# Writing out a slot loop and regrouping TensorE's attention and transpose work in a fused cross-attention and FFN block

## The chip, the cores and the metric

One core of a Trainium2 chip (trn2) runs the whole block as one program. The metric is the device time in microseconds (us) of that core. The kernel before took 517.38 us, the median of three runs (517.34 to 517.93). The profiled execution took 517.03 us, of which the span from the first to the last instruction is 514.8 us.

## What is computed

The block has 64 sequences of 64 tokens with 256 features, a cross-attention with 32 heads of 8 features, and a gated FFN with 1024 hidden units. Weights are transposed on the host; all the rest is on the core. The reference, cut to what matters:

```python
def xattn(x, context, Wq, Wk, Wv):
    q = x @ Wq.T; k_raw = context @ Wk.T; v_raw = context @ Wv.T
    q = q.reshape(b, n, 32, 8).transpose(0, 2, 1, 3)
    kv = concatenate([k_raw, v_raw], -1).reshape(b, m, 32, 8, 2)
    k, v = kv[..., 0].transpose(0, 2, 1, 3), kv[..., 1].transpose(0, 2, 1, 3)
    q, k = rmsnorm(q), rmsnorm(k)
    attn = softmax(einsum('bhnd,bhmd->bhnm', q, k) * 8 ** -0.5)
    return einsum('bhnm,bhmd->bhnd', attn, v).transpose(0, 2, 1, 3).reshape(b, n, 256)

def ffn(x, w_gate, w_up, w_down):
    return (silu(x @ w_gate.T) * (x @ w_up.T)) @ w_down.T

x = x + tanh(g_xattn[0]) * xattn(layernorm(x), ctx, Wq, Wk, Wv)
x = x + tanh(g_ffn[0]) * ffn(layernorm(x), w_gate, w_up, w_down)
```

## The kernel before

**Tiles.** Two sequences make a pair: 128 tokens, one per partition. There are 32 pairs (`PAIRS`), in 8 groups of 4 (`GROUP`); the FFN works on a group of 512 tokens at once. Each projection and FFN product is three fp32r matmuls (high by high, high by low, low by high; `product`, L316 to L321), so every operand is split by ScalarE (high part) and VectorE or GpSimd (the rest).

**Slots.** Work is pipelined by hand over 40 slots. Slot s is given to each engine by its own `emit(s)`, as a fixed list. In slot s TensorE does, in this order: the q and k projection of pair s-1 (12 matmuls), the second round of attention times v for pair s-3 (`attend(.., 1)`, 32 small matmuls in column tiles of 32, L387), the transposes of the second layer norm's output of pair s-4 (`y_transposes`, L405), the v projection of pair s-1 (6 matmuls), FFN piece 0, the transposes of the attention output of pair s-3 (`out_transposes`, L397), the transposes of the inputs of pair s (`transposes`, L329 and L332), the first round of scores of pair s-2 (L372), FFN pieces 1 and 2, the second round of scores, the first round of attention times v of pair s-2, and FFN pieces 3 to 5. An FFN piece (`FFN_PIECES`) is a gate or up product over 512 tokens (G or U, 6 matmuls of 512 columns) or half a down product (D, 12 matmuls of 256 columns). Slots repeat in fours by q: piece 0 is a G for q = 0 and 1, and a D for q = 2 and 3.

**Loop.** `slots(eng, emit)` emits slots 0 to 7 one by one, slots 8 to 31 as a hardware loop `Fori` with a body of 8 slots that runs three times, and slots 32 to 39 one by one. TensorE, ScalarE, VectorE and GpSimd each have that loop; in it a wait compares a semaphore with a register. SyncE (the queue of the loads and of the DMA transposes) is written out for all 34 slots.

**Other engines' order.** ScalarE, in slot s: `squares` (L507), `take_oT` (L526: copies the attention product of pair s-3 out of PSUM, so that `out_transposes` can read it), `y_hi` (L511), `take_v` (L501: four copies of v out of PSUM), the tanh of piece 0 if it is a G (L537), `t_hi` (L491), the exponentials (L487), and more. VectorE has `y_lo` (L696) behind `first_norm` (L616), then its part of piece 0, `inverses` (L664), `normalize`, `residual`, `t_lo` (L622) and, behind GpSimd's Newton steps for pair s-1 (L804 to L811), `qk_norm` (L644). GpSimd starts each slot with the variance and inverse root for `first_norm` (L791, L796).

**What shares memory.** v and the input transposes share bank 3, so `transposes(s)` waits for `take_v(s-1)`. The y transposes share bank 7 with half of the scores, so the first scores wait for `y_lo` of the same slot. `vz` holds v for the attention product in 2 buffers; `take_v` waits until `attend` of two pairs earlier is done. VectorE clears `vz` and `kz` at the start (L724 to L729), and ScalarE starts its slots when these are done.

Of the kernel before, what the change touches and what calls it, by code (L numbers as in the profile page):

```python
# [26 lines left out]
VW = 2 * HD  # L27
KROW = 4 * HD
# [15 lines left out]
class Step:  # L44
# [8 lines left out]
    def __init__(self, turn, half, q, looped):  # L53
        self.turn, self.half, self.q, self.looped = turn, half, q, looped
        self.grp = turn * 2 + half

    def back(self, n):

        place = GROUP * self.half + self.q - n
        turns, place = divmod(place, 2 * GROUP)  # L60
        return Step(self.turn + turns if turns else self.turn, place // GROUP, place % GROUP, self.looped)

    def exists(self):

        return self.looped or 0 <= GROUP * self.grp + self.q < PAIRS
# [14 lines left out]

    def ring(self, n):
        return (GROUP * self.half + self.q) % n

    def pieces(self):

        out = []
        for piece in FFN_PIECES[self.q]:
            back = 2 if piece[0] == "D" else 1
            ok = self.looped or 0 <= self.grp - back < GROUPS
            out.append(piece if ok else None)  # L90
        return out


def slots(eng, emit):

    two_groups = [(half, q) for half in range(2) for q in range(GROUP)]
    for half, q in two_groups:
        emit(Step(0, half, q, False))
    with eng.Fori(1, GROUPS // 2) as turn:
        for half, q in two_groups:  # L100
            emit(Step(turn, half, q, True))
    for half, q in two_groups[:GROUP + 4]:
        emit(Step(GROUPS // 2, half, q, False))
# [8 lines left out]
FIRST = Step(0, 0, 0, False)  # L112


def is_first(s):
    return not s.looped and (s.grp, s.q) == (0, 0)
# [5 lines left out]
def filling(s):  # L122
    return not s.looped and 0 <= GROUP * s.grp + s.q < FILL_PAIRS


def feeding(s):
    return s.looped or GROUP * s.grp + s.q >= GROUP + 3
# [8 lines left out]
def flamingo_block(nc, x, ctx_in, g_attn, g_ffn, w_qkv, w_up, w_down, out):  # L136
# [8 lines left out]
    with stack:  # L145
# [38 lines left out]
        vz_flat = sb("vz", [P, 2 * HEADS // 2 * 2 * 2 * VW])  # L184
        vz = vz_flat[:, :].rearrange("p (u t b a c) -> p u t b a c", u=2, b=2, a=2, c=VW)
# [63 lines left out]
        def split_in_slot(s):  # L249

            if s.looped or s.grp > 0 or not 1 <= s.q <= 3:
                return []
            return [QKV_PIECES + 2 * s.q - 2, QKV_PIECES + 2 * s.q - 1]
# [5 lines left out]
        def _(sp):  # L259
# [38 lines left out]
            load_pair(Step(0, 0, 0, False))  # L298
            load_weights(0)
            load_weights(1)  # L300
            for q in range(1, GROUP):
                load_pair(Step(0, 0, q, False))
# [4 lines left out]
            for i in range(PAIRS + 2):  # L307
                group, q = divmod(i, GROUP)
                emit(Step(group // 2, group % 2, q, False))
# [3 lines left out]
        def _(pe):  # L313
# [22 lines left out]
            def project(s, part):  # L336

                if not s.looped:
                    pe.wait_ge(S["w_lo"], QKV_PIECES)
# [35 lines left out]
            def attend(s, r):  # L375
# [5 lines left out]
                for k in range(TPR // 2):  # L381
                    for b in range(2):
                        for j in range(4):
                            tt, u = 2 * k + j // 2, j % 2
                            t = 2 * (TPR * r + tt) + u
                            col = (TPR // 2 * r + k) * P + b * SEQ
                            last = mm(o_ps[32 * j:32 * j + 32, col:col + SEQ],  # L387
                                      vz[:, s.ring(2), t, b, :, :].rearrange("p a c -> p (a c)"),
                                      p32[:, r, u, tt * P + b * SEQ:tt * P + (b + 1) * SEQ], start=True, stop=True)
# [19 lines left out]
            def ffn_piece(s, i):  # L409
# [3 lines left out]
                if piece[0] == "D":  # L413
                    _, j, part = piece
                    if (j, part) == (0, 0):
                        pe.wait_ge(S["gt_done"], s.group_count(CH, 1))
                        if not s.looped:
                            pe.wait_ge(S["w_lo"], len(pieces))
# [13 lines left out]
                if c == 0 and not up:  # L432
                    pe.wait_ge(S["yT_hi_done"], s.group_count(GROUP, 0))
                    pe.wait_ge(S["yT_lo_done"], s.group_count(GROUP, 0))
                    if not s.looped:
# [3 lines left out]
                if n < 3:  # L439
                    wait(pe, S["out_ready"], s.group_count(GROUP, 2, n + 2) if s.looped or s.grp > 1 else 0)  # L440
# [30 lines left out]
            slots(pe, emit)  # L471
# [3 lines left out]
        def _(act):  # L475
# [18 lines left out]
            def take_v(s):  # L494

                act.wait_ge(S["v_done"], s.done())
                wait(act, S["pv_done"], s.done(2, ROUNDS))
                for b in range(2):
                    heads = v_ps[SEQ * b:SEQ * (b + 1), :].rearrange("p (t a d) -> p t a d", a=2, d=HD)
                    for a in range(2):  # L500
                        last = nc.scalar.activation(vz[SEQ * a:SEQ * (a + 1), s.ring(2), :, b, a, 0:HD], heads[:, :, a, :],  # L501
                                                    ACT.Copy)
# [40 lines left out]
            def store_out(s):  # L543

                if s.looped or s.grp >= 2:
                    if s.q == 1:
                        last = not s.looped and s.grp - 2 == GROUPS - 1
# [39 lines left out]
            slots(act, emit)  # L587
# [4 lines left out]
        def _(dve):  # L592
# [181 lines left out]
            slots(dve, emit)  # L774
# [3 lines left out]
        def _(pool):  # L778
# [65 lines left out]
            slots(pool, emit)  # L844
# [26 lines left out]
```

## Time and profile before

| | |
|---|---|
| median of three runs | 517.38 us |
| profiled execution | 517.03 us |
| span of the profile | 514.8 us |
| TensorE matmul busy | 471.9 us (92%) |
| VectorE, ScalarE, GpSimd busy | 345.6, 265.9, 302.7 us |
| mean granted TensorE clock | 0.96 of full speed |
| DMA engines busy, mean | about 40% |

Times in rows are microseconds from the span's start. PE is TensorE, PEld its weight loads, DVE VectorE, ACT ScalarE, POOL GpSimd. A row of the timeline gives start, duration, engine, line, operation, out<-in, shape and count; a bracket says how long the engine sat idle before it and what ended that. Matmuls overlap, so a start to start distance says what one costs, and the duration printed says when its result is there.

### The profile page before, as it was taken

How to read it: one execution, taken by the hardware profiler on the slowest of the kernel's cores; microseconds unless marked ns; L12 is line 12 of the kernel's file. 1: busy time of each engine (PE TensorE's matmuls, PEld its weight loads, DVE VectorE, ACT ScalarE, POOL GpSimd, SP SyncE). 2: the span in 40 equal slices, each digit the busy share in tenths (PEclk: the TensorE clock that was granted, in tenths of full speed). 3: DMA queues.
4: the chain of work that ended last, by engine and by line, in shares of the span. 5: the costliest groups of instructions: out<-in, count | busy, mean ns of one | idle time of the engine just before them, and what ended most of it. 6: DMA issues, size and time to landing. Idle time of an engine off the chain costs nothing.

```text
span 514.8 us, 14538 instructions
## 1 busy us (share of the span) xinstructions
PE 471.9 (92%) x5504; PEld 403.5 (78%) x5504; DVE 345.6 (67%) x783; ACT 265.9 (52%) x586; POOL 302.7 (59%) x649
## 2 busy tenths in 40 slices
PE   4476669999999999899999999899999999999997
PEld 3354557888988897788988898688988898869887
DVE  5657666788568867488578866588578866654441
ACT  3456455666456535566366545466366545642340
POOL 1555755687567765487567765577567765642340
PEclk9967787999999999899999999899999999999999
DMA  7267454446474436235464335245464334340101
GB/s 224 46 157 168 94 92 84 83 76 81 74 124 83 83 68 111 54 64 81 84 124 83 71 72 117 43 74 83 84 124 82 65 72 95 55 49 1 41 1 41
DMA packets 117131, 42.58 MB, mean 83 GB/s; under 512 B 102992, under 2 KB 116304, under 8 KB 117072
## 3 DMA queue, kind: packets, MB, share of 16 engines
q1 hardware_dynamic: 112800, 37.50, 39.5%
q10 hardware_dynamic: 4272, 4.20, 2.6%
q8 instruction: 48, 0.79, 0.7%
q14 instruction: 11, 0.09, 0.1%
HBM read 12.32 MB, written 4.19 MB: 32 GB/s over the span
## 4 chain that ended last, share of the span: by engine, by line
PE 83%; DVE 5%; issue 4%; POOL 3%; ACT 3%; DMA 2%; SPq 1%; POOLq 0%; ACTq 0%; DVEq 0%
PE bank L319 23%; PE bank L320 21%; PE bank L321 21%; PE bank L387 7%; PE bank L372 4%; PE bank L397 2%; PE bank L405 2%; PE bank L329 1%; PE bank L332 1%; DVE wup_lo L599 1%; DMA kT<-kz 1%; POOL nt L804 1%; POOL rqk L811 1%; POOL nt L806 1%; ACT p L487 1%
## 5 line engine op out<-in xcount | busy, mean ns | idle before, releaser
L826 POOL TENSOR_TENSOR h_lo<-hb,h_hi 128x512 fp32r<-128x512 f32 x64 | 82.6, 1293 | 52.9 <-ACT h_hi L541 52.7
L319 PE MATMUL bank<-yT_hi,wup_hi 128*128 128x512 f32 x256 | 105.2, 411 | 0.0
L320 PE MATMUL bank<-yT_lo,wup_hi 128*128 128x512 f32 x256 | 101.3, 396 | 0.0
L321 PE MATMUL bank<-yT_hi,wup_lo 128*128 128x512 f32 x256 | 101.2, 395 | 0.0
L817 POOL TENSOR_TENSOR kz<-qk,kz 128x256 f16<-128x256 f32 x64 | 48.9, 782 | 51.4 <-ACT kz L520 51.4
L319 PE MATMUL bank<-wdn_hi,h_hi 128*128 128x256 f32 x256 | 74.3, 290 | 0.1
L487 ACT ACTIVATE p<-bank 128x512 f32<-128x512 f32 x128 | 69.0, 594 | 8.0 <-PE bank L372 7.9
L321 PE MATMUL bank<-wdn_hi,h_lo 128*128 128x256 f32 x256 | 72.1, 282 | 0.0
L320 PE MATMUL bank<-wdn_lo,h_hi 128*128 128x256 f32 x256 | 71.9, 281 | 0.0
L319 PE MATMUL bank<-wqkv_hi,tT_hi 128*128 128x256 f32 x192 | 62.5, 326 | 8.3 <-issue 4.6
L541 ACT ACTIVATE h_hi<-hb 128x512 fp32r<-128x512 f32 x64 | 40.2, 628 | 53.2 <-DVE hb L720 53.2
L715 DVE SCALAR_TENSOR_TENSOR hb<-hb,bank 128x512 f32<-128x512 f32 x64 | 43.8, 684 | 30.2 <-ACT hb L537 30.1
L537 ACT ACTIVATE hb<-bank 128x512 f32<-128x512 f32 x64 | 37.9, 592 | 41.7 <-PE bank L321 41.6
L320 PE MATMUL bank<-wqkv_lo,tT_hi 128*128 128x256 f32 x192 | 58.4, 304 | 0.0
L321 PE MATMUL bank<-wqkv_hi,tT_lo 128*128 128x256 f32 x192 | 58.2, 303 | 0.0
L319 PEld LDWEIGHTS bank<-yT_hi,wup_hi 128*128 128x128 f32 x256 | 48.2, 188 | 11.8
L321 PEld LDWEIGHTS bank<-yT_hi,wup_lo 128*128 128x128 f32 x256 | 48.1, 188 | 11.6
L320 PEld LDWEIGHTS bank<-yT_lo,wup_hi 128*128 128x128 f32 x256 | 48.2, 188 | 9.0
L319 PEld LDWEIGHTS bank<-wqkv_hi,tT_hi 128*128 128x128 f32 x192 | 41.0, 214 | 11.6 <-issue 8.2
L319 PEld LDWEIGHTS bank<-wdn_hi,h_hi 128*128 128x128 f32 x256 | 48.3, 189 | 1.9 <-DVE hb L715 0.5
L804 POOL TENSOR_TENSOR nt<-half_ms,rqk 128x64 f32<-128x64 f32 x96 | 33.6, 350 | 26.0 <-DVE rqk L638 21.0
L720 DVE TENSOR_TENSOR hb<-hb,bank 128x512 f32<-128x512 f32 x64 | 43.9, 685 | 7.4 <-PE bank L321 2.3
(69 smaller groups left out, 963.3 us busy)
## 6 DMA issues: line engine op xcount, KB each, us to landing
xbuf<-x SPq DMA_DIRECT2D x32, 128.0 KB, 2.1
cbuf<-ctx_in SPq DMA_DIRECT2D x32, 128.0 KB, 2.2
out<-obuf ACTq DMA_DIRECT2D x7, 512.0 KB, 3.2
stage<-w_up SPq DMA_DIRECT2D x4, 512.0 KB, 4.8
kT<-kz SPq DMA_TRANSPOSE x64, 4.5
stage<-w_down SPq DMA_DIRECT2D x2, 512.0 KB, 5.3
stage<-w_qkv SPq DMA_DIRECT2D x2, 384.0 KB, 3.3
qT<-q SPq DMA_TRANSPOSE x32, 3.3
```

Source lines behind the costliest of these rows:

```text
L319: mm(o, lh, rh, start=first, stop=False)
L320: mm(o, lh, rl, start=False, stop=False)
L321: return mm(o, ll, rh, start=False, stop=last)
L387: last = mm(o_ps[32 * j:32 * j + 32, col:col + SEQ], vz[:, s.ring(2), t, b, :, :].rearrange("p a c -> p (a c)"), p32[:, r, u, tt * P + b * ...
L487: nc.scalar.activation(p32[:, r, u, :], s_ps[u][:, :], ACT.Exp, scale=SCALE).then_inc(S["p_done"], 1)
L537: nc.scalar.activation(hb[:, c % 3, :], ffn_bank(piece)[:, :], ACT.Tanh, scale=0.5).then_inc(S["tanh_done"], 1)
L541: nc.scalar.activation(h_hi[:, c, :], hb[:, c % 3, :], ACT.Copy).then_inc(S["h_hi_done"], 1)
L715: v.scalar_tensor_tensor(out=buf, in0=buf, scalar=1.0, in1=ffn_bank(piece)[:, :], op0=ALU.add, op1=ALU.mult).then_inc(S["gt_done"], 1)
L720: v.tensor_tensor(buf, buf, ffn_bank(piece)[:, :], ALU.mult).then_inc(S["h_done"], 1)
L804: g.tensor_tensor(nt[:, :], half_ms[:, :], rqk[:, :], ALU.mult).then_inc(S["nt1"], 1)
L817: last = g.tensor_tensor(kz_rows(1, a), k32(a), kz_rows(0, a), ALU.subtract)
L826: g.tensor_tensor(h_lo[:, c, :], hb[:, c % 3, :], h_hi[:, c, :].bitcast(F32), ALU.subtract).then_inc(S["h_lo_done"], 1)
```

## The change

All engines are now written out slot by slot; no step is looped and every wait is on a constant. `attend(.., 1)` and `y_transposes` move behind the v projection and piece 0 on TensorE, in one block with the input transposes and the output transposes; `transposes(s)` now stands ahead of `out_transposes`. ScalarE's list follows: `take_v` and the tanh of piece 0 first, then `y_hi` and `take_oT`. `vz` gets three buffers. The order of VectorE, GpSimd and SyncE is as it was. The diff, cut to its core:

```diff
+V_RING = 3
-def slots(eng, emit):
-    two_groups = [(half, q) for half in range(2) for q in range(GROUP)]
-    for half, q in two_groups:
-        emit(Step(0, half, q, False))
-    with eng.Fori(1, GROUPS // 2) as turn:
-        for half, q in two_groups:
-            emit(Step(turn, half, q, True))
-    for half, q in two_groups[:GROUP + 4]:
-        emit(Step(GROUPS // 2, half, q, False))
+def slots(emit):
+    for i in range(PAIRS + 2 * GROUP):
+        group, q = divmod(i, GROUP)
+        emit(Step(group // 2, group % 2, q))
...
-        vz_flat = sb("vz", [P, 2 * HEADS // 2 * 2 * 2 * VW])
-        vz = vz_flat[:, :].rearrange("p (u t b a c) -> p u t b a c", u=2, b=2, a=2, c=VW)
+        vz_flat = sb("vz", [P, V_RING * HEADS // 2 * 2 * 2 * VW])
+        vz = vz_flat[:, :].rearrange("p (u t b a c) -> p u t b a c", u=V_RING, b=2, a=2, c=VW)
...
             def emit(s):                     # tensor
                 run(project, s.back(1), "qk")
-                run(attend, s.back(3), 1)
-                run(y_transposes, s.back(4))
                 run(project, s.back(1), "v")
                 ffn_piece(s.back(2), 0)
+                run(y_transposes, s.back(4))
+                run(attend, s.back(3), 1)
+                run(transposes, s)
                 run(out_transposes, s.back(3))
-                run(transposes, s)
                 run(scores, s.back(2), 0)
...
             def take_v(s):
                 act.wait_ge(S["v_done"], s.done())
-                wait(act, S["pv_done"], s.done(2, ROUNDS))
+                wait(act, S["pv_done"], s.done(V_RING, ROUNDS))
...
             def emit(s):                     # scalar
                 run(squares, s.back(1))
-                run(take_oT, s.back(3))
-                run(y_hi, s.back(4))
                 run(take_v, s.back(1))
                 ffn_event(s.back(2), 0)
+                run(y_hi, s.back(4))
+                run(take_oT, s.back(3))
                 if not is_first(s):
                     run(t_hi, s)
```

The rest of the diff takes `looped` out of `Step`, `split_in_slot`, `store_out` and of TensorE's waits on weights, which are now issued only in the slots that first need them.

## Rows read from the trace of the kernel before

**Rows 1.** Part 1 of the page: busy time, share of the span, instructions.
```profile
PE   471.9 (92%) x5504; PEld 403.5 (78%) x5504; DVE 345.6 (67%) x783; ACT 265.9 (52%) x586; POOL 302.7 (59%) x649
```
**Rows 2.** Part 4 of the page: the chain that ended last, by engine.
```profile
PE 83%; DVE 5%; issue 4%; POOL 3%; ACT 3%; DMA 2%; SPq 1%; POOLq 0%; ACTq 0%; DVEq 0%
```
**Rows 3.** Timeline, TensorE, from the last q/k matmul of slot 20.
```profile
266.67 0.28 PE L321 MATMUL bank<-wqkv_hi,tT_lo 128*128 128x256 f32 x1
266.88 0.65 PE L387 MATMUL bank<-p,vz 128*32 128x64 f32 x32
267.46 0.44 PE L405 MATMUL bank<-ident,yn 128*128 128x128 f32 x2
267.66 0.36 PE L319 MATMUL bank<-wqkv_hi,tT_hi 128*128 128x256 f32 x1
267.86 0.28 PE L320 MATMUL bank<-wqkv_lo,tT_hi 128*128 128x256 f32 x1
267.98 0.28 PE L321 MATMUL bank<-wqkv_hi,tT_lo 128*128 128x256 f32 x1
```
**Rows 4.** Timeline, TensorE, from the last matmul of slot 20's piece 0.
```profile
269.61 0.39 PE L321 MATMUL bank<-yT_hi,wup_lo 128*128 128x512 f32 x1
269.84 0.60 PE L397 MATMUL bank<-ident,oT 128*128 128x128 f32 x4
270.28 0.38 PE L329 MATMUL bank<-ident,xn 128*128 128x128 f32 x2
270.50 0.38 PE L332 MATMUL bank<-ident,cbuf 128*128 128x128 f32 x2
270.81 0.41 PE L372 MATMUL bank<-qT,kT 64*128 64x64 f16 x16
```
**Rows 5.** Timeline, ScalarE, slot 20.
```profile
267.60 0.60 ACT L526 ACTIVATE oT<-bank 128x512 f32<-128x512 f32 x1
268.09 0.38 ACT L511 ACTIVATE yT_hi<-bank 128x256 fp32r<-128x256 f32 x1
...
270.04 0.60 ACT L537 ACTIVATE hb<-bank 128x512 f32<-128x512 f32 x1 [0.28 <-PE bank L321]
```
**Rows 6.** Timeline, all engines, slots 7 and 33.
```profile
80.67 1.08 PE L387 MATMUL bank<-p,vz 128*32 128x64 f32 x32
81.82 0.60 ACT L526 ACTIVATE oT<-bank 128x512 f32<-128x512 f32 x1 [0.44 <-PE bank L387]
...
453.61 0.58 ACT L526 ACTIVATE oT<-bank 128x512 f32<-128x512 f32 x1
...
454.24 0.66 PE L397 MATMUL bank<-ident,oT 128*128 128x128 f32 x4
```
**Rows 7.** Timeline, TensorE: first scores of slots 15, 16, 19; first matmul of slot 16.
```profile
196.53 0.41 PE L372 MATMUL bank<-qT,kT 64*128 64x64 f16 x16
...
207.64 0.39 PE L319 MATMUL bank<-wqkv_hi,tT_hi 128*128 128x256 f32 x1 [2.35 <-issue]
...
214.65 0.41 PE L372 MATMUL bank<-qT,kT 64*128 64x64 f16 x16
...
256.78 0.41 PE L372 MATMUL bank<-qT,kT 64*128 64x64 f16 x16
```
**Rows 8.** Timeline, start: VectorE's clearing of vz, ScalarE's first squares.
```profile
8.50 1.76 DVE L724 MEMSET vz<- 128x2048 f32 x1 [0.38 <-issue]
...
11.98 0.60 ACT L507 ACTIVATE sq<-bank 128x512 f32<-128x512 f32 x1 [2.84 <-DVE kz L729]
```
**Rows 9.** Timeline, slot 22: VectorE's first norm, the weight load behind it.
```profile
297.96 0.41 DVE L616 TENSOR_SCALAR xn<-xbuf,mv,rstd 128x256 f32<-128x256 f32 x1 [0.51 <-POOL rstd L796]
...
298.43 0.20 PEld L329 LDWEIGHTS bank<-ident,xn 128*128 128x128 f32 x2 [0.22 <-DVE xn L616]
```
**Rows 10.** Timeline, VectorE's `qk_norm` in slot 5; TensorE's first scores in slot 33.
```profile
64.58 0.69 DVE L644 TENSOR_TENSOR qk<-bank,rqk 128x512 f32<-128x512 f32 x1 [0.95 <-POOL rqk L811]
...
455.96 0.41 PE L372 MATMUL bank<-qT,kT 64*128 64x64 f16 x16 [1.06 <-DMA kT<-kz]
```

More of the change, by code:

```diff
@@ L44, with __init__ @@
 class Step:
-    def __init__(self, turn, half, q, looped):
-        self.turn, self.half, self.q, self.looped = turn, half, q, looped
+    def __init__(self, turn, half, q):
+        self.turn, self.half, self.q = turn, half, q
         self.grp = turn * 2 + half
@@ L60, in back @@
         turns, place = divmod(place, 2 * GROUP)
-        return Step(self.turn + turns if turns else self.turn, place // GROUP, place % GROUP, self.looped)
+        return Step(self.turn + turns, place // GROUP, place % GROUP)
     def exists(self):
-        return self.looped or 0 <= GROUP * self.grp + self.q < PAIRS
+        return 0 <= GROUP * self.grp + self.q < PAIRS
     def done(self, back=0, per=1):
@@ L109, in run @@
         work(pair, *more)
-FIRST = Step(0, 0, 0, False)
+FIRST = Step(0, 0, 0)
 def is_first(s):
-    return not s.looped and (s.grp, s.q) == (0, 0)
+    return (s.grp, s.q) == (0, 0)
 FILL_PAIRS = 6
 def filling(s):
-    return not s.looped and 0 <= GROUP * s.grp + s.q < FILL_PAIRS
+    return 0 <= GROUP * s.grp + s.q < FILL_PAIRS
 def feeding(s):
-    return s.looped or GROUP * s.grp + s.q >= GROUP + 3
+    return GROUP * s.grp + s.q >= GROUP + 3
 def wait(eng, sem, value):
@@ L249, in split_in_slot @@
         def split_in_slot(s):
-            if s.looped or s.grp > 0 or not 1 <= s.q <= 3:
+            if s.grp > 0 or not 1 <= s.q <= 3:
                 return []
@@ L336, in project @@
             def project(s, part):
-                if not s.looped:
+                if is_first(s):
                     pe.wait_ge(S["w_lo"], QKV_PIECES)
@@ L416, in ffn_piece @@
                         pe.wait_ge(S["gt_done"], s.group_count(CH, 1))
-                        if not s.looped:
+                        if s.grp == 2:
                             pe.wait_ge(S["w_lo"], len(pieces))
@@ L434, in ffn_piece @@
                     pe.wait_ge(S["yT_lo_done"], s.group_count(GROUP, 0))
-                    if not s.looped:
+                    if s.grp == 1:
                         pe.wait_ge(S["w_lo"], UP_PIECES)
@@ L439, in ffn_piece @@
                 if n < 3:
-                    wait(pe, S["out_ready"], s.group_count(GROUP, 2, n + 2) if s.looped or s.grp > 1 else 0)
+                    wait(pe, S["out_ready"], s.group_count(GROUP, 2, n + 2) if s.grp > 1 else 0)
                 elif up:
@@ L469, in emit @@
                 ffn_piece(s.back(2), 5)
-            slots(pe, emit)
+            slots(emit)
         @block.scalar
@@ L543, in store_out @@
             def store_out(s):
-                if s.looped or s.grp >= 2:
+                if s.grp >= 2:
                     if s.q == 1:
-                        last = not s.looped and s.grp - 2 == GROUPS - 1
+                        last = s.grp - 2 == GROUPS - 1
                         for j in range(GROUP) if last else (None,):
@@ L586, in _ @@
             act.wait_ge(S["kz_zeroed"], 1)
-            slots(act, emit)
+            slots(emit)
             act.wait_ge(S["out_stored"], 16 * (GROUPS - 1 + GROUP))
@@ L773, in _ @@
             zero_and_halve_gate()
-            slots(dve, emit)
+            slots(emit)
         @block.gpsimd
@@ L842, in emit @@
                 h_rest(s.back(2), 5)
-            slots(pool, emit)
+            slots(emit)
 def kernel(x, ctx_2048, g_xattn, g_ffn, L0_xattn_Wq, L0_xattn_Wk, L0_xattn_Wv,
```

14 lines of the change are left out of this document (8 added, 6 removed).

## The prediction, made before the changed kernel was run

> **What bounds the kernel now.** I read the page's busy shares first: TensorE is busy 92% of the span [rows 1] and holds 83% of the chain that ended last [rows 2]. So I went on to its timeline. In slots 8 to 31 its work is back to back: slot 20 has no idle time between its last q/k matmul and its first scores [rows 3, 4], and first scores follow each other by about 14.03 us (256.78 to 270.81) [rows 4, 7]. There, every tenth added to TensorE's list or to a wait in it is a tenth of the total. Three places differ. In slots 1 to 7 the time goes by a chain through VectorE, GpSimd's Newton steps and the DMA transposes, and TensorE waits. At the start of slots 16 and 24 TensorE idles for "issue". In slot 33 it waits for the k transposes [rows 10].
>
> **The loop.** The reader should see in [rows 7] that slot 16, the first of the loop's second pass, starts behind 2.35 us of idle time that no other engine ended, and that the scores of slots 15 and 16 lie 18.12 us apart where 14.03 is usual: 4.09 us. The idle is 2.35 of it; the rest is slower matmuls behind it, at a lower granted clock. The other place, slot 24, has 2.27 us idle and 18.04 us, so 4.01. Neither the entry to the loop (slot 8) nor its exit (slot 32) shows such a gap, and the written-out slots 32 to 39 run without one. So the gap belongs to the jump back, there are two jumps, and writing the slots out takes off 4.09 + 4.01 = **8.1 us**. Bounds: at least the idle itself, 4.6; at most 8.1. I take 8.1, since the slow matmuls stand directly behind the idle. Register waits I cost at nothing: slots 31 and 32 show the same distances on either side of the loop's exit.
>
> A rule speaks against this term. The Trainium skill (Advanced Engine Details and Errata, Control Flow Timing) puts an unconditional branch at about 51 ns. By it the two jumps would be worth 0.1 us together, and the sum below would end 8 us higher.
>
> **The moved block.** What does it take out? In [rows 3] the step from the last q/k matmul to the attention product is 0.21 instead of 0.117, and the first v matmul behind the y transposes takes 0.20 to the next instead of 0.12: some 0.09 + 0.08 for changes of kind. What does it put in? One change from the y transposes to the attention product, which I price as the step from the input transposes to the scores, 0.31 for two transposes with the change against 0.22 without [rows 4]: 0.09. So the matmul work alone gets shorter by 0.08 a slot.
>
> But a cover is lost. `out_transposes` needs ScalarE's copy `take_oT` of the product that `attend` has just made. Before, the y transposes, the v projection and piece 0 lay between (267.46 to 269.84, 2.4 us [rows 3, 4]) and hid it. Now only the four input transposes lie between, 0.44. The distances, from the start of the last q/k matmul (266.67, with scores 4.14 later [rows 3, 4]):
> - v starts at 0.12, takes 6 x 0.117 = 0.70; piece 0, a G, 6 x 0.233 = 1.40; y transposes with the change 0.31; `attend` starts at 2.53.
> - its result is there 0.65 later [rows 3]; ScalarE starts 0.07 after that (80.67 + 1.08 = 81.75 to 81.82 [rows 6]): 3.25.
> - the copy takes 0.60, and TensorE starts 0.05 behind it (453.61 + 0.58 = 454.19 to 454.24 [rows 6]): 3.90.
> - four transposes, 0.44, with 0.06 for a weight load that nothing hides (0.66 against 0.60 [rows 4, 6]) and 0.09 for the change to the scores: 4.49.
>
> So scores start 4.49 instead of 4.14 behind the last q/k matmul: **0.35 us more**, of which TensorE sits idle about 0.3 ahead of L397. A D piece gives the same difference. Behind the scores the list is unchanged.
>
> Is ScalarE free for it? In a G slot the tanh starts at the last G matmul + 0.43 (269.61 to 270.04 [rows 4, 5]), so at 2.42; it takes 0.60, and the next operation starts 0.11 before its end (267.60 + 0.60 against 268.09 [rows 5]): `y_hi` at 2.91. That takes 0.38, so `take_oT` could start at 3.18, against 3.25 needed. It just fits. `take_v` now comes right behind the squares, is done before piece 0 is, and waits for no one with three buffers. `y_lo` follows `y_hi` and ends at about 3.8, ahead of the scores that share its bank. VectorE's `inverses` moves 0.7 later in D slots, where `qk_norm` waits for Newton longer than that; the slots' cross-engine chain stays as long.
>
> For the inputs, q = 2 slots had a wait of about 0.2 for `xn` [rows 9], which waits for GpSimd's inverse root, late by a backlog that grows from q = 0 to q = 2. Slots that are 0.35 longer take most of it away, and the input transposes, half a microsecond earlier, then find `xn` ready; so this wait goes. The 24 slots 8 to 31 give 24 x 0.35 - 6 x 0.19 = **+7.2 us**. Bounds: from 0, if some cover is found that I miss, to 24 x 0.65 = 15.6, if ScalarE is late by 0.3 each time.
>
> **Third v buffer.** It lengthens the clearing of `vz` from 2048 to 3072 columns: 1.76 x 0.5 = 0.88, with 0.05 for the ones. ScalarE's first squares wait for the clearing that follows (2.84 us, releaser kz [rows 8]) and the Newton chain of the fill starts from the squares, so all of it is on the path: **+0.9 us** (bounds 0 and 1.0). SBUF room costs nothing.
>
> **Fill and end.** In slots 3 to 7 `out_transposes` comes 0.7 to 2 us later, but VectorE waits for Newton ahead of `qk_norm`, at least the 0.95 of slot 5 [rows 10], and that hides nearly all: +0.1 (0 to 1). In slots 32 to 34 there are no input transposes, so nothing covers the copy: 0.35 + 0.44 = 0.8 each. The wait of 1.06 for k [rows 10] takes up most of the first two (+0.2 stays); slot 34 pays 0.8: **+1.0**. No DMA is moved on SyncE's queue or past another; what more code is fetched runs beside the work, as in the slots that were written out before.
>
> **The sum.** -8.1 + 7.2 + 0.9 + 0.1 + 1.0 = +1.1 to +1.2 us on the profiled 517.03, so 518.2. The median of the runs lies 0.35 above the profiled one, so I forecast **518.6 us**. With +-0.05 a slot its own range is 517.3 to 519.9. A measurement of this kernel can tell about 0.2% (1.0 us) from no change, so this forecast lies on that border.
>
> **Rivals.**
> - *Faster: the regrouping saves more than it exposes.* If a change of kind costs nothing where both neighbours are fp32 (transposes to attention product and back), 0.09 on entry goes, and if the copy's latency seen in isolated slots is shorter in dense ones by as much, 0.18 x 24 = 4.3 us: **514.3**. For it: the two y transposes behind `attend` take 0.20, no more than elsewhere [rows 3]. Against: the step from transposes to scores does pay 0.09 [rows 4]. The Trainium skill (TensorEngine Tiling (Array Packing), Key Properties) says that a change of tiling mode drains the array; the attention product in column tiles of 32 still stands between full-size transposes, so by it no change of mode is saved.
> - *Clearly slower: ScalarE becomes the bound in the block.* The margin ahead of `take_oT` in G slots is 0.07. It decides from there: if tanh or `y_hi` runs 0.3 later (a `take_v` held by late squares, as the backlog does at q = 1 and 2), the copy and all behind it move by 0.3. In 12 G slots that is 3.6 us: **522.2**.
> - *The code does not run straight.* If the written-out slots still pay the two stops for fetched code somewhere, the 8.1 comes back: **526.7**. Against: the slots already written out show none. The Trainium skill (Advanced Engine Details and Errata, ISA Cache) gives each engine's instruction cache two lines of 256 instructions. The idle at the jump back fits that [rows 7]; that a straight run is fetched in time is what the written-out slots show.
>
> **Chances.** Forecast 0.50, split 0.27 slower and 0.23 same; faster rival 0.20 (0.17 faster, 0.03 same); ScalarE rival 0.20; code rival 0.07; 0.03 for others. So faster 0.19, same 0.26, slower 0.55. The range leaves out the code rival and the ends of the other two: 514.8 to 522.
>
> **What would show it.** Right: no "issue" idle at slots 16 and 24; TensorE's L397 idle about 0.3 us in each steady slot, ended by ScalarE L526, some 7 us in all; first scores 14.35 us apart; slot 22's wait for `xn` gone; the first squares 0.9 later; L526 starting 0.07 behind `attend`. Wrong: L526 later than that with ScalarE busy ahead of it (second rival); first scores below 14.25 apart (first rival); new "issue" idles at regular distances (third).

## The result and the profile after

The changed kernel took 522.36 us, the median of five runs (520.04 to 522.55), against 517.38 (517.34 to 519.64) for the kernel before: a ratio of 1.0074, interval 1.0044 to 1.0103. So it is slower, as forecast, but by 5.0 us between the medians, or 3.8 us by the ratio (2.3 to 5.3), where +1.2 was forecast. The median lies 0.36 us above the top of the range; the ratio times 517.38 gives 521.2, inside it. The profiled execution took 521.32 us, with a span of 519.5 and a mean granted TensorE clock of 0.97.

Where the time lies, by the start of the q/k projection of slots 8 and 32 in the two profiles, and the end of the span:

| stretch | before | after | difference | forecast |
|---|---|---|---|---|
| start to slot 8 | 92.68 | 96.89 | +4.21 | +1.0 |
| slots 8 to 31 | 345.53 | 344.73 | -0.80 | -0.9 |
| slot 32 to the end | 76.59 | 77.88 | +1.29 | +1.0 |

Two of three stretches came out near what was worked out; the surprise is the fill. First part 1 and the chain of part 4 of the page, which answer to [rows 1, 2]:

```profile
PE 474.8 (91%) x5504; PEld 401.5 (77%) x5504; DVE 349.2 (67%) x783; ACT 271.5 (52%) x586; POOL 304.3 (59%) x649
...
PE 80%; ACT 9%; DVE 4%; issue 3%; POOL 3%; DMA 1%; POOLq 0%; SPq 0%; ACTq 0%; DVEq 0%
```

ScalarE's share of the chain goes from 3% to 9%: the copy of the attention product is now on it. "issue" falls from 4% to 3%.

The block of slot 20 after, the timeline of TensorE from the last q/k matmul; it answers to [rows 3, 4]:

```profile
270.57 0.28 PE L320 MATMUL bank<-wqkv_hi,tT_lo 128*128 128x256 f32 x1
270.69 0.28 PE L318 MATMUL bank<-wqkv_hi,tT_hi 128*128 128x256 f32 x1
...
272.79 0.38 PE L404 MATMUL bank<-ident,yn 128*128 128x128 f32 x2
273.10 0.65 PE L386 MATMUL bank<-p,vz 128*32 128x64 f32 x32
273.68 0.44 PE L328 MATMUL bank<-ident,xn 128*128 128x128 f32 x2
273.95 0.38 PE L331 MATMUL bank<-ident,cbuf 128*128 128x128 f32 x2
274.47 0.66 PE L396 MATMUL bank<-ident,oT 128*128 128x128 f32 x4
275.06 0.41 PE L371 MATMUL bank<-qT,kT 64*128 64x64 f16 x16
```

and ScalarE's timeline beside it, which answers to [rows 5]:

```profile
272.98 0.60 ACT L536 ACTIVATE hb<-bank 128x512 f32<-128x512 f32 x1 [0.28 <-PE bank L320]
273.48 0.38 ACT L510 ACTIVATE yT_hi<-bank 128x256 fp32r<-128x256 f32 x1
273.82 0.60 ACT L525 ACTIVATE oT<-bank 128x512 f32<-128x512 f32 x1
```

Counted from 270.57: `attend` starts at 2.53, the copy at 3.25, `out_transposes` at 3.90 and the scores at 4.49. Each is the distance of the prediction to 0.01 us. The copy starts 0.07 behind the end of the attention product (273.10 + 0.65 = 273.75 to 273.82), so ScalarE isn't late: `y_hi` started at 2.91, as worked out.

The waits view (engine, line and releaser; us in total, times, longest) says the same of the whole run. After:

```profile
PEld bank L396 <- ACT oT L525: 12.6, 30, 0.9
...
PE bank L396 <- ACT oT L525: 2.6, 5, 0.7
```

and of the kernel before, beside [rows 6]:

```profile
PE bank L319 <- issue: 4.6, 2, 2.3
...
PEld bank L397 <- ACT oT L526: 0.9, 2, 0.5
```

The wait for `oT` comes in 30 slots instead of 2, about 0.4 us each as the weight load sees it; of that the matmuls still in the array cover a part (273.95 + 0.38 = 274.33 to 274.47 leaves 0.14 of bare idle). By starts, two transposes take 0.22 [rows 4], so that `out_transposes` comes 0.30 later than it could (273.95 + 0.22 = 274.17 to 274.47): the 0.3 of the prediction. The two stops for "issue" at the jump back, 4.6 us, have no row after the change. First scores of slots 15 and 16 are one steady slot apart:

```profile
203.25 0.41 PE L371 MATMUL bank<-qT,kT 64*128 64x64 f16 x16
...
217.59 0.41 PE L371 MATMUL bank<-qT,kT 64*128 64x64 f16 x16
```

14.34, against 18.12 in [rows 7]. That much for the steady slots. Two places of the fill differ. The first is the clearing of `vz` and the first squares, which answer to [rows 8]:

```profile
9.34 2.62 DVE L723 MEMSET vz<- 128x3072 f32 x1 [0.59 <-issue]
12.10 0.41 DVE L726 MEMSET vz<- 64x96 f32 x2
12.79 0.91 DVE L728 MEMSET kz<- 128x1024 uint32 x1 [0.28 <-issue]
13.79 0.60 ACT L506 ACTIVATE sq<-bank 128x512 f32<-128x512 f32 x1 [3.62 <-DVE kz L728]
```

The squares come 1.81 us later than the 11.98 before, 0.84 of it because the clearing itself started later (9.34 against 8.50). The second is slot 7, TensorE's first scores:

```profile
88.28 0.41 PE L371 MATMUL bank<-qT,kT 64*128 64x64 f16 x16 [2.42 <-issue]
```

and the same place before:

```profile
85.51 0.41 PE L372 MATMUL bank<-qT,kT 64*128 64x64 f16 x16 [0.37 <-issue]
```

In these windows (start:end, length, busy time and instructions of each engine, granted clock, DMA share, GB/s) the rest of slot 7 behind its first scores stands first, slots 8 to 31 second. After:

```profile
88.30:96.80 8.50, 8.50 (x88) 6.47 (x89) 4.51 (x10) 4.43 (x9) 2.31 (x5) 0.80 0.56 91
96.90:441.60 344.70, 341.59 (x4129) 288.51 (x4128) 253.02 (x577) 197.38 (x432) 227.25 (x480) 1.00 0.45 83
```

and before:

```profile
85.50:92.60 7.10, 7.09 (x88) 5.59 (x89) 5.18 (x11) 4.66 (x10) 3.91 (x10) 1.00 0.38 85
92.70:438.20 345.50, 340.89 (x4129) 292.73 (x4128) 250.49 (x577) 191.86 (x432) 225.83 (x480) 0.99 0.45 83
```

The same 88 matmuls took 8.50 us at a granted clock of 0.80 behind 2.42 us of idle time, and 7.10 at 1.00 behind 0.37: 1.4 us more. The profile puts both waits down to "issue", but the DMA transposes of k tell what they were for. The view of `kT` in these windows, after and then before (durations and starts of the two transposes, then the time from issue to landing):

```profile
L285 SPq DMA_TRANSPOSE kT<-kz x2: 1342/1744/2146, 82.3 to 83.7; - x2
...
DMA to landing us min/median/max: 4.1/4.3/4.5
```

```profile
L286 SPq DMA_TRANSPOSE kT<-kz x2: 1342/1662/1982, 79.6 to 81.0; - x2
...
DMA to landing us min/median/max: 4.1/4.3/4.4
```

The second one lands at 83.7 + 4.5 = 88.2 and at 81.0 + 4.4 = 85.4, and the scores start 0.1 behind it in both kernels. So slot 7 waits for k, and k comes 2.7 later after the change. Over slots 8 to 31 TensorE is 0.7 us busier and yet 0.8 us sooner done.

### The profile page after: what moved, and what is told of

It reads as the page before. It is cut to its first block, busy times and chain, and to the rows that moved or that the text cites. A ratio compares the mean times of both kernels' runs of the same rounds, so it can differ in the third digit from the quotient of the medians.

```text
span 519.5 us, 13760 instructions
## 1 busy us (share of the span) xinstructions
PE 474.8 (91%) x5504; PEld 401.5 (77%) x5504; DVE 349.2 (67%) x783; ACT 271.5 (52%) x586; POOL 304.3 (59%) x649
## 4 chain that ended last, share of the span: by engine, by line
PE 80%; ACT 9%; DVE 4%; issue 3%; POOL 3%; DMA 1%; POOLq 0%; SPq 0%; ACTq 0%; DVEq 0%
PE bank L318 24%; PE bank L320 21%; PE bank L319 21%; PE bank L386 5%; PE bank L371 4%; PE bank L396 4%; ACT oT L525 3%; ACT hb L536 2%; DVE wup_lo L598 1%; ACT yT_hi L510 1%; DMA stage<-w_qkv 1%; ACT p L486 1%; POOL nt L803 1%; ACT vz L500 1%; PE bank L404 1%
## 5 line engine op out<-in xcount | busy, mean ns | idle before, releaser
L318 PE MATMUL bank<-wqkv_hi,tT_hi 128*128 128x256 f32 x192 | 59.7, 311 | 4.3 <-DVE tT_lo L621 4.3
L319 PEld LDWEIGHTS bank<-wdn_lo,h_hi 128*128 128x128 f32 x256 | 48.3, 189 | 0.0
L320 PEld LDWEIGHTS bank<-wdn_hi,h_lo 128*128 128x128 f32 x256 | 48.3, 189 | 0.0
```

Of the source, the lines that this page charges most:

```text
L318: mm(o, lh, rh, start=first, stop=False)
L319: mm(o, lh, rl, start=False, stop=False)
L320: return mm(o, ll, rh, start=False, stop=last)
```

## The experiments

The questions: is the gain of 8 us the loop's; is the loss the uncovered copy; and what made the fill four times as dear as forecast: the new order in it, the third buffer, the clock, or nothing that the change does? All kernels ran in three batches; each batch has its own runs of the kernel before, and the third ran on another chip than the first two. "Q8" is the start of slot 8 in the run's profile, the next column the length of slots 8 to 31.

| run | median us | ratio to before (95%) | Q8 | slots 8 to 31 |
|---|---|---|---|---|
| *batch 1, before 519.06* | | | | |
| written out only | 510.39 | 0.9822 (0.9786 to 0.9858) | 95.60 | 336.98 |
| and third buffer | 511.92 | 0.9849 (0.9813 to 0.9886) | 97.30 | 336.98 |
| new order, but old in the fill | 521.29 | 1.0037 (1.0016 to 1.0058) | 97.14 | 344.52 |
| scores ahead of `out_transposes` | 522.81 | 1.0076 (1.0053 to 1.0098) | 104.23 | 339.00 |
| *batch 2, before 518.68* | | | | |
| changed kernel again | 520.70 | 1.0042 (1.0020 to 1.0064) | 96.67 | 344.51 |
| GpSimd clears the third buffer | 519.53 | 1.0032 (1.0005 to 1.0059) | 94.99 | 344.52 |
| copy twice, new order | 533.49 | 1.0284 (1.0229 to 1.0339) | 97.46 | 356.20 |
| TensorE busy ahead of slot 7's scores | 519.50 | 1.0016 (0.9991 to 1.0040) | 95.04 | 344.71 |
| *batch 3, before 519.34* | | | | |
| only the y transposes moved | 520.93 | 1.0048 (1.0021 to 1.0075) | 96.09 | 345.98 |
| copy twice, old order | 511.39 | 0.9869 (0.9809 to 0.9929) | 96.48 | 336.80 |
| best version | 508.66 | 0.9813 (0.9766 to 0.9859) | 93.54 | 336.96 |
| kernel before again | 520.32 | 1.0014 (0.9982 to 1.0045) | 94.64 | 345.50 |

**Written out only.** The changed kernel with the old order on TensorE and ScalarE and two buffers.

```diff
-V_RING = 3
+V_RING = 2
...
+                run(attend, s.back(3), 1)
+                run(y_transposes, s.back(4))
                 run(project, s.back(1), "v")
                 ffn_piece(s.back(2), 0)
-                run(y_transposes, s.back(4))
-                run(attend, s.back(3), 1)
-                run(transposes, s)
                 run(out_transposes, s.back(3))
+                run(transposes, s)
...
+                run(take_oT, s.back(3))
+                run(y_hi, s.back(4))
                 run(take_v, s.back(1))
                 ffn_event(s.back(2), 0)
-                run(y_hi, s.back(4))
-                run(take_oT, s.back(3))
```

> The changed kernel with the old order of TensorE and ScalarE and two v buffers: only the writing out of the slots is left. My theory (each jump back costs 4.1 us, nothing else in the loop costs): 8.1 us below the kernel before, so about 509.3 us; slots 16 and 24 as long as slots 12 and 20, no slot changed otherwise. Rival (the stop is fetched code, and comes back elsewhere in written-out code): within 2 us of the kernel before, with new idle of TensorE put down to issue.

Slots 8 to 31 are 8.55 us shorter than before (345.53 - 336.98), and slots 16 and 20 take 14.00 and 13.99. First scores on either side of the former jump, in TensorE's timeline of this kernel:

```profile
199.34 0.41 PE L371 MATMUL bank<-qT,kT 64*128 64x64 f16 x16
...
213.37 0.41 PE L371 MATMUL bank<-qT,kT 64*128 64x64 f16 x16
```

14.03 apart instead of 18.12. The edit took away the loop and nothing else of the steady slots, so the loop's price is shown: 8.55 us. The slots around the two jumps hold 8.1 of it; where the rest lies stands further down. It also shows something about the fill. The fill of this kernel does what that of the kernel before does, with the same work in the same order (its slots were written out already), and still slot 8 starts at 95.60 and not at 92.68. A difference of 2.9 us in the fill between two profiles need not come from an edit.

**The third buffer.** The same kernel with `V_RING = 3`.

> As e1_written_out_only, with three v buffers. Theory: the longer clearing of vz puts the first squares and the whole fill 0.93 us later, so 0.9 us over e1_written_out_only, start of slot 8 later by as much, steady slots the same. Rival (the fill takes it in, since its waits are for other things): no difference.

It cost 1.5 us (511.92 - 510.39). The first squares of "written out only" stand first, those with the third buffer second, each from the timeline of its start:

```profile
9.29 1.76 DVE L723 MEMSET vz<- 128x2048 f32 x1 [0.38 <-issue]
...
12.78 0.60 ACT L506 ACTIVATE sq<-bank 128x512 f32<-128x512 f32 x1 [1.41 <-DVE kz L728]
```

```profile
9.51 2.62 DVE L723 MEMSET vz<- 128x3072 f32 x1 [0.59 <-issue]
...
13.96 0.60 ACT L506 ACTIVATE sq<-bank 128x512 f32<-128x512 f32 x1 [3.21 <-DVE kz L728]
```

The clearing and its ones take 0.86 + 0.08 longer, the 0.9 of the prediction. The squares come 1.18 later, 0.22 of it because the clearing started later, and slot 8 comes 1.70 later: 1.01 of that is there at the scores of slot 7 (87.00 and 88.01), and 0.69 is added behind them, where the granted clock was 0.73 instead of 0.80. The steady slots are the same to 0.01 us, so the third buffer is worth nothing in the old order. The start of the clearing at 9.29, against 8.50 [rows 8], is a part of the fill's own variation: nothing ahead of it differs.

**Old order in the fill.** The changed kernel with the old lists of both engines for slots 0 to 7.

```diff
+                if s.pair() < 2 * GROUP:
+                    run(attend, s.back(3), 1)
+                    run(y_transposes, s.back(4))
+                    run(project, s.back(1), "v")
+                    ffn_piece(s.back(2), 0)
+                    run(out_transposes, s.back(3))
+                    run(transposes, s)
+                    run(scores, s.back(2), 0)
+                else:
...
```

> The changed kernel, with the old order in slots 0 to 7 only. Theory A (the 3.2 us that the fill lost beyond the clearing come from the new order: late out_transposes ahead of the scores in slot 4, and a long wait ahead of the scores in slot 7 that leaves a low TensorE clock behind it): slot 8 starts at about 93.7 us and the total falls by about 3 us against the changed kernel. Rival B (they come from where the clock and the weight loads happen to fall in a run): start of slot 8 and total as in the changed kernel, 96 to 97 us and 520 to 522.5 us.

Slot 8 starts at 97.14, where the changed kernel had 96.89 and, run again, 96.67. The medians agree: 2.2 us over the kernel before in this batch, 2.0 for the changed kernel in its own. So the new order costs nothing that can be seen in the fill, and the late `out_transposes` are hidden, as the prediction had it (+0.1). It is a sum of two parts, though: with the old order the scores of slot 7 came 0.6 to 0.8 earlier (0.3 of it from earlier squares), and behind them the stretch to slot 8 took 9.7 us at a granted clock of 0.69, not 8.6 at 0.80.

**Scores ahead of the output transposes.** If the uncovered copy is the loss, covering it with the scores has to bring it back.

```diff
                 run(transposes, s)
-                run(out_transposes, s.back(3))
                 run(scores, s.back(2), 0)
+                run(out_transposes, s.back(3))
```

> The changed kernel with the first scores ahead of out_transposes, so that 0.34 us of scores and two changes of tiling lie over ScalarE's copy as well. Theory (0.35 us of each slot is the exposed copy): TensorE's wait ahead of out_transposes goes from 0.3 us to nothing, steady slots from 14.33 to about 14.0 us, total 7 to 8 us below the changed kernel. Rival (the slot is longer for another reason, such as more changes of kind): slots stay at 14.3 us.

The steady slots went most of the way: 344.73 became 339.00, 5.7 us less, and the wait for `oT` fell from 12.6 us to 0.9. The old order has 336.98, so 2.0 us did not come back, and no run says why. And the total is no better, as slot 8 starts 7.3 us later. The waits view of this kernel:

```profile
DVE rinv L663 <- PE bank L396: 47.5, 32, 5.6
...
PE bank L371 <- DMA kT<-kz: 13.2, 5, 4.0
...
PEld bank L396 <- ACT oT L525: 0.9, 1, 0.9
```

In the fill TensorE's scores wait longer for the DMA transposes of k: 14.0 us, of which 13.2 are put down to the DMA and 0.8 to "issue", against 6.0 in the changed kernel (0.8 and 5.2). Now `out_transposes` is queued behind that wait, and VectorE's list waits for it in turn (`rinv`, 47.5 us against 23.4). That puts the normalisation of the next pair later, and so the next k. The total of this kernel alone would have spoken against the theory; the stretch where it applies speaks for it.

**The changed kernel again**, beside its variants.

> The changed kernel itself, beside the next three on one chip, so that their starts of slot 8 can be compared. Theory (steady slots and the end are fixed, the fill is what varies): slots 8 to 31 take 344.7 us again, slot 8 starts between 95.5 and 98.5 us. Rival (the steady slots vary from run to run): slots 8 to 31 differ by over 0.5 us.

520.70 against 518.68, so +2.0 us (1.0 to 3.3 by the interval of the ratio) where the first comparison had +5.0. Its steady slots take 344.51, its slot 8 starts at 96.67. Between the two comparisons both medians moved towards each other: the kernel before by +1.3, the changed kernel by -1.7.

**GpSimd clears the third buffer**, before its first slot, while it has nothing else to do.

```diff
+            g.memset(vz_flat[:, 2 * VZ_COLS:3 * VZ_COLS], 0.0).then_inc(S["third_zeroed"], 1)
...
-                v.memset(vz_flat[:, :], 0.0).then_inc(S["zeroed"], 1)
+                v.memset(vz_flat[:, 0:2 * VZ_COLS], 0.0).then_inc(S["zeroed"], 1)
```

> The changed kernel, with the third v buffer cleared by GpSimd, which is idle then, instead of VectorE. Theory: the first squares come 0.93 us earlier, and the total falls by 0.9 to 1.8 us against the changed kernel on this chip. Rival (the fill takes the clearing in): no difference.

1.2 us less than the changed kernel (519.53 against 520.70), and slot 8 at 94.99, 1.7 earlier. The start of this kernel, all engines:

```profile
1.82 0.95 POOL L789 MEMSET vz<- 128x1024 f32 x1
...
8.98 1.76 DVE L725 MEMSET vz<- 128x2048 f32 x1 [0.38 <-issue]
...
12.54 0.60 ACT L507 ACTIVATE sq<-bank 128x512 f32<-128x512 f32 x1 [1.67 <-DVE kz L730]
```

The squares come 1.29 earlier than in the changed kernel run again (12.54 against 13.83), and 0.40 of that is the earlier start of the clearing. With the addition of the buffer above (+1.5) the medians give 1.2 to 1.5 us for the third buffer from two sides. In the old order the runs of the two kernels don't overlap (510.2 to 510.6 and 511.4 to 512.4); in the new order they do, so there the size is loose and 0.9 is not ruled out.

**The copy twice, new order and old.** `take_oT` copies the product into a spare tile first, and then into `oT`. In the new order 0.6 us of ScalarE should be paid in each slot, in the old one (written out, two buffers) hidden.

```diff
+                nc.scalar.activation(oT2[:, :], o_ps[:, :], ACT.Copy)
                 nc.scalar.activation(oT[:, :], o_ps[:, :], ACT.Copy).then_inc(S["oT_done"], 1)
```

> The changed kernel with ScalarE's copy of the attention product made twice, once into a spare tile. Theory (nothing covers the copy in the new order): each slot grows by one copy, 0.48 to 0.6 us, so slots 8 to 31 take 356 to 359 us instead of 344.7, and TensorE's wait ahead of out_transposes grows from 0.35 to about 0.85 us. Rival (the copy is covered and the slot is longer by changes of kind): slots 8 to 31 within 1 us of 344.7. In the order before, where 2.4 us lie over it, the same doubling should cost under 1 us.

> The doubled copy of e8_copy_twice_new_order in the old order, written out. Theory (2.4 us lie over the copy): slots 8 to 31 take 337.0 us, under 1 us more. Rival (ScalarE is near its limit, and any more work on it lengthens slots in either order): slots 8 to 31 longer by over 5 us.

New order: 356.20 against 344.51, which is 0.49 us for each of the 24 slots (the 0.60 of the copy less the 0.11 by which two operations of ScalarE overlap). Old order: 336.80 against 336.98, so nothing. The waits view of the new order with the second copy, where TensorE's own rows now show the wait too:

```profile
PEld bank L397 <- ACT oT L527: 26.5, 30, 1.4
...
PE bank L397 <- ACT oT L527: 19.5, 29, 1.2
```

The copy is on the path in the new order, in full, and off it in the old one. With the row-by-row agreement above, the uncovered copy is shown as the loss of the steady slots.

**TensorE kept busy ahead of slot 7's scores.** The changed kernel with nine extra matmuls of 512 columns in the wait of slot 7; their result isn't used.

```diff
+                if s.pair() == 2 * GROUP - 1:
+                    for _ in range(9):
+                        mm(ffn_ps[0][:, :], wup_hi[:, 0, 0:P], wup_hi[:, 0, 0:512], start=True, stop=True)
                 run(scores, s.back(2), 0)
```

> The changed kernel with nine matmuls whose result is not used, of 512 columns, put ahead of the first scores of slot 7, where TensorE waited 2.4 us for the k transposes and ran at a lower granted clock afterwards. Theory (the idle time brings the clock down, and slot 7 pays for it): granted clock 1.0 behind those scores, slot 7 shorter by about 1.4 us, total down by as much. Rival (the low clock behind the scores has another cause): slot 7 as long as before or longer.

The window behind the scores of slot 7 in this kernel, with the columns as above:

```profile
87.90:95.00 7.10, 7.10 (x89) 5.59 (x89) 4.44 (x10) 4.32 (x9) 2.83 (x6) 1.00 0.52 101
```

and in the changed kernel run again in the same batch, without the extra matmuls:

```profile
88.00:96.60 8.60, 8.56 (x88) 6.54 (x89) 4.52 (x10) 4.55 (x9) 3.00 (x7) 0.80 0.53 86
```

The scores start no later (87.9 against 88.0), the clock stays at 1.00, and the stretch takes 7.10 instead of 8.60. The run's median is 1.2 us lower. So the idle time ahead, not the work behind it, takes the clock down, and that costs 1.2 to 1.5 us.

**Only the y transposes moved.** Old order with `y_transposes` behind piece 0 and the input transposes ahead of the output transposes, so that changes of kind and the exposed copy come apart. ScalarE's `y_hi` moves behind `take_v` and the tanh, `take_oT` stays in its old place.

```diff
                 run(attend, s.back(3), 1)
-                run(y_transposes, s.back(4))
                 run(project, s.back(1), "v")
                 ffn_piece(s.back(2), 0)
+                run(y_transposes, s.back(4))
+                run(transposes, s)
                 run(out_transposes, s.back(3))
-                run(transposes, s)
                 run(scores, s.back(2), 0)
```

> Written out, two v buffers, and only y_transposes moved into the block; attend and take_oT stay where they were, so 2.1 us still lie over the copy. Theory (a change of kind costs about 0.08 us a slot, and y_transposes behind attend do not add one of their own): slots 8 to 31 take 337.0 us as in e1_written_out_only, within 0.6 us. Rival (grouping transposes with transposes saves a change of kind): 0.08 us a slot less, 335.0 us.

Missed: 345.98 instead of about 337. The y transposes share bank 7 with half of the scores, and with only the two other sets of transposes between them `y_lo` isn't out of the bank in time. The wait in this kernel's view of waits:

```profile
PE bank L371 <- DVE yT_lo L695: 8.1, 23, 0.9
```

So this run says nothing on the price of a change of kind, which stays unmeasured. It does show a second cover that the block needs: in the changed kernel `attend` stands between the y transposes and the scores and covers `y_hi` and `y_lo`; without it they cost about what the copy does (9.0 us over the old order's 336.98).

**The kernel before again.** Was the fill of its first profile usual?

> The kernel before itself, for a second profile of its fill. Theory (its fill varies from run to run as much as that of the changed kernel): slots 8 to 31 take 345.5 us again, slot 8 starts anywhere from 91.5 to 97 us. Rival (the profile at hand is typical and the changed kernel's fill is slower for a reason in the change): slot 8 starts within 0.7 us of 92.7 us.

No. Slot 8 starts at 94.64 instead of 92.68, and slot 7 looks like that of the changed kernel:

```profile
86.00:94.60 8.60, 8.57 (x88) 6.64 (x89) 4.44 (x10) 4.40 (x9) 3.02 (x7) 0.80 0.50 90
94.70:440.10 345.40, 340.81 (x4129) 292.52 (x4128) 250.55 (x577) 191.94 (x432) 226.53 (x480) 0.99 0.45 82
```

with its first scores in TensorE's timeline:

```profile
86.03 0.41 PE L372 MATMUL bank<-qT,kT 64*128 64x64 f16 x16 [1.94 <-issue]
```

1.94 us of idle time instead of 0.37, and the low clock behind it. The steady slots agree with the first profile to 0.03 us. If all else is constant, the spans of this kernel's runs (513.4 to 519.2) put the start of slot 8 between 91.3 and 97.1. The first profile was near the good end.

The fills of ten profiles side by side, from timelines and windows; the last two columns are the stretch from the scores of slot 7 to slot 8 and the clock granted in it:

| run | first squares | k transposes of slot 7 | scores of slot 7 | idle ahead | to slot 8 | clock |
|---|---|---|---|---|---|---|
| before | 11.98 | 79.60 | 85.51 | 0.37 | 7.17 | 1.00 |
| before again | 12.56 | 80.04 | 86.03 | 1.94 | 8.61 | 0.80 |
| written out only | 12.78 | 80.93 | 87.00 | 2.51 | 8.60 | 0.80 |
| and third buffer | 13.96 | 82.15 | 88.01 | 3.00 | 9.29 | 0.73 |
| old order in the fill | 13.54 | 81.44 | 87.46 | 3.16 | 9.68 | 0.69 |
| changed kernel | 13.79 | 82.28 | 88.28 | 2.42 | 8.61 | 0.80 |
| changed kernel again | 13.83 | 82.12 | 88.04 | 2.29 | 8.63 | 0.80 |
| GpSimd clears the third | 12.54 | 80.38 | 86.36 | 2.14 | 8.63 | 0.80 |
| busy ahead of scores | 14.22 | 81.55 | 87.88 | filled | 7.16 | 1.00 |
| best version (next) | 12.12 | 80.41 | 86.38 | filled | 7.16 | 1.00 |

So the fill is three pieces. The first squares move with the clearing of `vz`. From there to the k transposes of slot 7 it takes 67.3 to 68.5 us, whichever the order. And the scores to slot 8 take 7.2, 8.6 or 9.3 to 9.7 us, longer the longer TensorE sat idle ahead. The first profile of the kernel before had the earliest squares and the full clock. In it the low clock fell ahead of the wait for k, which hid it (a granted clock of 0.67 from 77.8 to 85.1, against 0.75 from 77.4 to 84.1 in its repetition); it also brought TensorE late to the wait (at 85.14, against 84.09), and so the idle time was short.

**The best version.** Written out, old order, two buffers; all of `vz` cleared by GpSimd, behind its variance and inverse root of slot 0; and the nine matmuls of slot 7, whose result isn't used.

> Written out, old order, two v buffers; GpSimd clears vz in place of VectorE, and nine matmuls without use keep TensorE busy ahead of slot 7's first scores. Theory (the clearing holds up the first squares, and the idle time of slot 7 brings the clock down): 1.0 us from the clearing and 1.4 us from the clock below e1_written_out_only, so about 508 us. Rival (the fill takes both in): 510.4 us.

508.66 us, ratio 0.9813: faster than the kernel before by 1.9% and, by the ratios of the two batches, than the changed kernel by 2.3% to 2.6%. The squares are no longer held by the clearing, but by the projection, so that they come only 0.66 earlier than in "written out only" where 1.0 was expected:

```profile
12.12 0.60 ACT L509 ACTIVATE sq<-bank 128x512 f32<-128x512 f32 x1 [2.04 <-PE bank L320]
```

Over "written out only" it gains 1.7 us by the medians, of two batches and two chips; in ratios the intervals overlap, so how much the two additions bring together is not settled to better than that. In the profiles slot 8 starts 2.06 earlier, 0.62 of it ahead of the scores of slot 7 and 1.44 behind them.

## Why the prediction was right or wrong

**The loop, -8.1.** Right, and slightly small. The written-out kernel gained 8.55 us in slots 8 to 31; two jumps at 4.05 are 8.1 of it. The rest is the wait for `xn`: slots 14, 22 and 30 took 14.25 to 14.31 in the kernel before, and 14.11 to 14.12 in the written-out one, 0.5 in all. The waits of the kernel before have it three times:

```profile
PEld bank L329 <- DVE xn L616: 0.6, 3, 0.2
```

and those of the written-out kernel have no such row. Taking the slow matmuls behind the idle into the price was right: the idle rows hold only 4.6. The Trainium skill (Advanced Engine Details and Errata, Control Flow Timing) gives about 51 ns for an unconditional branch, from which the estimate for two jumps is 0.1 us. As the price of a loop's jump back the measurement decides against it.

**The moved block, +7.2.** Right in mechanism; the net came out by two misses that cancel. Each of the four distances of slot 20 came out to 0.01 us, and slots take 14.33, 14.33, 14.40 to 14.45 and 14.36 for q = 0 to 3, with 14.35 forecast. But against the written-out kernel in the old order the block costs 344.73 - 336.98 = 7.75 us, 0.32 a slot, where 24 x 0.35 = 8.4 was put in. And the 1.1 taken off for the wait for `xn` was too much and had the wrong reason: only three of the six q = 2 slots had that wait, 0.5 us in all, and it goes with the loop in the old order too, so longer slots are not what removes it. Together with the loop the 24 slots gained 0.80 where 0.9 was forecast. One check was named loosely: "some 7 us" of idle time for L396. The weight load's row shows 12.6 in 30 slots and the matmuls' own row 2.6, since matmuls in the array cover part of what the weight load waits.

**The third buffer, +0.9 (0 to 1.0).** Undersized. By the medians it cost 1.5 us in the old order and, less surely, 1.2 in the new, above my upper bound. The clearing itself is 0.94 longer, as forecast. In the two profiles of the old order 1.0 is lost up to the scores of slot 7 and 0.7 more to the lower clock behind the longer wait, a term that the sum did not have. That the excess is always the clock is not shown.

**The fill, +0.1 (0 to 1).** Right for the new order: with the old order in the fill nothing is gained, and from the first squares to the k transposes of slot 7 the time is 67.3 to 68.5 us in profiles with the new order and 67.5 to 68.3 in those with the old. What failed is the step that took the fill from one profiled execution as if it were fixed. It varies by several us from run to run in the kernel before itself, because the clearing starts earlier or later and because TensorE's wait in slot 7 is now short, now about 2 us, and behind the long one 1.4 us go to the lower clock. My range had bounds for the edits and none for that.

**The end, +1.0.** It was +1.29, near enough, and the traces show the mechanism. `out_transposes` waits 0.72 us for `oT` in each of slots 32, 33 and 34, and the wait of 1.06 for k in slot 33 is gone. The scores of slot 33 come 18.00 us behind the start of slot 32 instead of 17.75: 0.25 for two slots, with 0.2 forecast. The other 1.04 comes from slot 34 on, with 0.8 forecast.

**The sum.** With the third buffer at its measured size it is -0.8 + 1.3 + 1.2 to 1.5, so +1.7 to +2.0, and beside each other in one batch the two kernels lie 2.0 apart. The other 3 us of the first comparison did not repeat. In its profiles the low fill of the kernel before accounts for 2.0 of them (94.64 in the repetition for 92.68). By the medians, of five runs each there, 1.3 lie with the kernel before (517.38, then 518.68) and 1.7 with the changed kernel (522.36, then 520.70). No edit accounts for that. That five runs caught a fill that varies by several us at uncommon places is the likely reading, and it is not shown.

**The rivals.** ScalarE as the bound fell, though the measured 522.36 is almost its 522.2; a number alone would have chosen it. Its copy starts 0.07 behind the attention product, and slot 20 has the forecast distances. Stalls of straight code fell: no "issue" idle of TensorE's matmuls is new in slots 8 to 31, and their TensorE clock is 1.00. Regrouping that saves more than it exposes fell as a whole, as slots are 14.35 apart and not 14.17; how much a change of kind costs in itself was not isolated.

**Open.** What moves the start of the clearing (8.50 and 9.08 in two profiles of the kernel before, up to 9.97 in its variants) and the places where the low clock falls in the fill; how much the third buffer costs in the new order; the 2.0 us that the scores over the copy didn't bring back; the price of a change of kind.

## What to carry to other kernels

Before you put a consumer next to its producer on one engine, ask what covers the hop through the other engine between them: here 0.07 + 0.60 + 0.05 us behind the product, hidden by 2.4 us of matmuls before and by 0.44 after, cost 7.75 us in 24 slots, nearly all of the 8.55 that writing out the loop gave. A change of several parts wants its parts run alone; here the part with the gain was worth 8.6 us, and the copy, the third buffer and the end took more than that. And where a difference lies in a fill that waits, profile both kernels twice on one chip before explaining it.

## What the hardware showed that was not expected

- **The jump back of a loop costs 4.0 to 4.1 us** with a body of eight slots (about 1400 matmuls): 2.3 us in which TensorE has nothing to run, the rest as slower matmuls (a granted clock of 0.69 over the next 3.4 us). In the straight code TensorE shows no such stop in slots 8 to 31: slots 16 and 20 take 14.00 and 13.99.
- **An idle stretch of TensorE costs again behind its end.** Behind 1.9 to 2.5 us of idle time in slot 7 the granted clock was 0.80 over the next 8.6 us (a mean of its two levels, 1.2 and 2.4 GHz), and 88 matmuls took 1.4 us more. Behind 3.0 to 3.2 us it was 0.69 to 0.73 and they took 2.1 to 2.5 more. Behind 0.37 us, or with unused matmuls in the gap in two kernels, it was 1.00. Filling the gap took 1.2 us off the median.
- **Steady slots repeat to 0.1%, the fill doesn't.** Slots 8 to 31 took 345.53 and 345.50 us in two profiles of the kernel before, 344.73 and 344.51 in two of the changed one, while the start of slot 8 moved by 2.0 us in the first kernel and 0.2 in the second.
- **The chain from TensorE through ScalarE and back is exact enough to add up.** 0.07 to ScalarE's start, 0.60 for the copy, 0.05 back: a second copy added 0.49 in every slot.
